# A new order of the chunk loop's work on four engines of a fused attention and expert kernel

## The diff under test

The order of the functions in the loop's lists on GpSimd, ScalarE, TensorE and VectorE; no function, lag, tile or semaphore changes. On GpSimd `shift` goes behind `dispatch_first`. On VectorE `seen_so_far`, `slots_of`, `norm_scale` and `probabilities` come ahead of `add_scores`, and `add_z`, `add_h1`, `weights_of`, `h1_stats`, `turn_p` and `swiglu_b` stand behind `row_max`.

```diff
-staged(pool, CHUNKS, [(dispatch_second, 7), (shift, 2), (dispatch_first, 6), (rstd, 4)], 4, CHUNKS)
+staged(pool, CHUNKS, [(dispatch_second, 7), (dispatch_first, 6), (shift, 2), (rstd, 4)], 4, CHUNKS)
-staged(act, CHUNKS, [(copy_first, 1), (q_copy, 0), (tt_copy, 7), (weight_exp, 6), (at_copy, 4), (copy_second, 1), (norm_ffn, 5), (swish_tanh, 6), (v_copy, 3), (xft_copy, 5), (twin, 5), (k_copy, 0), (exps, 2)], 4, CHUNKS)
+staged(act, CHUNKS, [(weight_exp, 6), (copy_first, 1), (q_copy, 0), (tt_copy, 7), (at_copy, 4), (norm_ffn, 5), (copy_second, 1), (v_copy, 3), (swish_tanh, 6), (xft_copy, 5), (twin, 5), (k_copy, 0), (exps, 2)], 4, CHUNKS)
-staged(pe, CHUNKS, [(q_proj, 0), (ac_first, 1), (turn_t, 7), (pv_first, 4), (pv_second, 4), (ranks, 6), (ac_second, 1), (z_products, 7), (v_proj, 3), (wo, 4), (xft, 5), (k_proj, 0), (first_products, 5)], 4, CHUNKS)
+staged(pe, CHUNKS, [(q_proj, 0), (ac_first, 1), (pv_first, 4), (turn_t, 7), (pv_second, 4), (ranks, 6), (ac_second, 1), (v_proj, 3), (z_products, 7), (wo, 4), (xft, 5), (k_proj, 0), (first_products, 5)], 4, CHUNKS)
-staged(dve, CHUNKS, [(best_two, 6), (norm_scale, 5), (one_hots, 6), (sum_exps, 3), (add_scores, 2), (row_max, 2), (slots_of, 6), (clip_gate, 6), (clip_up, 6), (add_z, 7), (probabilities, 3), (add_h1, 4), (seen_so_far, 6), (h1_stats, 4), (weights_of, 6), (swiglu_b, 6), (turn_p, 3)], 4, CHUNKS)
+staged(dve, CHUNKS, [(best_two, 6), (clip_gate, 6), (one_hots, 6), (sum_exps, 3), (seen_so_far, 6), (slots_of, 6), (norm_scale, 5), (probabilities, 3), (add_scores, 2), (clip_up, 6), (row_max, 2), (add_z, 7), (add_h1, 4), (weights_of, 6), (h1_stats, 4), (turn_p, 3), (swiglu_b, 6)], 4, CHUNKS)
```

## The program it belongs to

```python
h = norm * cos(conv(x) + bias)
# attention, per position, over 32 segments, 8 heads of 16
q, k, v = split(layernorm(h) @ Wqkv.T)
AC = einsum('ibnd,jbnd->ijbn', q + r_w_bias, k)
BD = rel_shift(einsum('ibnd,jnd->ijbn', q + r_r_bias, r_k))
p = softmax((AC + BD) * scale, axis=1)
h = h + layernorm(h) + einsum('ijbn,jbnd->ibnd', p, v) @ Wo
# experts
xf = layernorm(h)
z = swiglu(xf @ shared_w1 + shared_b1) @ shared_w2 + shared_b2
w, idx = top_k(softmax(xf @ gate_w + gate_b), 2)
h = h + z + sum_over_two(w * expert_idx(xf))
```

## Baseline

| | |
|---|---|
| time, median of 3 runs | 680.75 us (679.74 to 682.22) |
| the profiled execution's own time | 688.77 us |
| its span in the profile | 687.0 us |
| busy over the span: TensorE, VectorE, ScalarE, GpSimd | 489.6, 550.3, 422.9, 408.3 us |
| busy from 95 to 190 us (95 us): the same four | 76.45, 64.28, 54.02, 38.79 us |
| busy from 190 to 282 us (92 us) | 79.81, 89.38, 57.78, 60.27 us |
| busy from 282 to 375 us (93 us) | 80.02, 87.31, 50.79, 66.18 us |
| granted TensorE clock in these three stretches | 0.82, 0.93, 0.82 |
| VectorE's share of the chain that ended last | 46% |

### One profiled run, no edit

One profiled execution on the slowest core, in us unless ns is written; L12 is line 12 of the kernel. 1 busy time (PEld: TensorE's weight loads), 2 busy tenths in 40 slices (PEclk: granted clock), 3 DMA queues, 4 the chain that ended last, 5 costly groups with the idle time before them and its releaser, 6 DMA issues.

```text
span 687.0 us, 21205 instructions
## 1 busy us (share of the span) xinstructions
PE 489.6 (71%) x6370; PEld 368.1 (54%) x6370; DVE 550.3 (80%) x1995; ACT 422.9 (62%) x1133; POOL 408.3 (59%) x457
## 2 busy tenths in 40 slices
PE   4877574987979989898888533778787878688000
PEld 3665232665756767676777422656565656566000
DVE  2999205579989999989998663999999999788386
ACT  3588553475747657556445314878887787777353
POOL 3699502226866666676667750666666666567454
PEclk9999695699999999989768755999999999989555
DMA  4133221333333333333311632333333333232697
GB/s 127 49 105 106 64 91 69 101 102 105 108 114 108 115 114 112 110 102 116 125 49 49 195 92 52 93 95 92 92 92 89 89 91 92 81 86 64 185 333 235
DMA packets 90725, 73.62 MB, mean 107 GB/s; under 512 B 9631, under 2 KB 77727, under 8 KB 90527
## 3 DMA queue, kind: packets, MB, share of 16 engines
q1 hardware_dynamic: 71135, 49.50, 25.0%
q0 software_dynamic: 8832, 17.93, 7.7%
q10 hardware_dynamic: 10688, 5.25, 2.7%
HBM read 36.57 MB, written 36.07 MB: 106 GB/s over the span
## 4 chain that ended last, share of the span: by engine, by line
DVE 46%; PE 16%; issue 14%; DMA 12%; POOL 4%; ACT 3%; DVEq 2%; SPq 2%; ACTq 0%; POOLq 0%
DVE bdt L1326 7%; DMA BD<-bd_d 4%; DVE bdt L1317 4%; DVE bdt L1330 3%; DVE SS L1132 3%; PE ps L853 2%; DVE bdt L1323 2%; DVE small L1138 2%; DMA bdt<-ys_d 2%; DVE QVP L1154 2%; DVE W L1239 2%; DMA bd_d<-bdt 2%; PE ps L880 2%; DVE bdt L1325 2%; DVE small L1142 1%
## 5 line engine op out<-in xcount | busy, mean ns | idle before, releaser
L579 POOL DMA_INDIRECT ys_d<-bdt x144 | 139.3, 967 | 93.6 <-issue 48.5
L562 POOL DMA_INDIRECT xs_d<-bdt,small x128 | 129.4, 1011 | 38.6 <-issue 33.3
L733 ACT ACTIVATE bdt<-QVP 128x424 f32 x144 | 80.2, 557 | 47.5 <-issue 45.0
L550 POOL TENSOR_TENSOR SS<-SS,small 128x512 f32<-128x512 f32 x32 | 36.2, 1149 | 93.3 <-DVE small L1138 93.3
L977 PE MATMUL ps<-bdt 128*128 128x192 f32 x288 | 76.9, 350 | 0.0
L981 PE MATMUL ps<-W,bdt 128*96 128x128 f32 x144 | 45.6, 317 | 42.3 <-DVE bdt L1333 39.8
L642 ACT ACTIVATE bdt<-ps 128x512 f32<-128x512 f32 x64 | 34.7, 594 | 47.2 <-PE ps L853 47.2
L1132 DVE TENSOR_TENSOR SS<-bdt,BD 128x1024 f32<-128x1024 f32 x16 | 30.8, 1928 | 40.4 <-DMA BD<-bd_d 40.4
L986 PE MATMUL ps<-bdt 128*128 128x128 f32 x288 | 58.2, 284 | 0.1
L737 ACT ACTIVATE bdt<-bdt 128x96 f32<-128x96 f32 x144 | 51.8, 360 | 9.5 <-DVE bdt L1325 9.4
L981 PEld LDWEIGHTS ps<-W,bdt 128*96 128x96 f32 x144 | 18.1, 125 | 68.9 <-DVE bdt L1333 68.2
(11 more groups left out here) (212 smaller groups left out, 1382.9 us busy)
## 6 DMA issues: line engine op xcount, KB each, us to landing
bdt<-xs_d SPq DMA_DIRECT2D x144, 64.5 KB
bd_d<-bdt SPq DMA_DIRECT2D x16, 528.0 KB, 3.0
BD<-bd_d SPq DMA_DIRECT2D x32, 256.0 KB
bdt<-ys_d SPq DMA_DIRECT2D x32, 256.0 KB, 4.0
res_d<-bdt SPq DMA_DIRECT2D x32, 128.0 KB, 2.2
res<-res_d SPq DMA_DIRECT2D x16, 256.0 KB, 8.8
out<-bdt ACTq DMA_DIRECT2D x16, 256.0 KB, 4.1
ys_d<-bdt POOLq DMA_INDIRECT x144, 2.3
```

The costliest lines, as they stand in the source:

```text
L562: pool.indirect_dma_start(out=xs_d, out_offset=bass.IndirectOffsetOnAxis(ap=sl32[s].bitcast(I32)[:, k * TILES + t:k * TILES + t + 1], axis=0),
L579: pool.indirect_dma_start(out=ys_d, out_offset=bass.IndirectOffsetOnAxis(ap=place[s].bitcast(I32), axis=0), in_=ye[s], in_offset=None).the ...
L733: act.activation(mine[s], table[:, bass.ds(c, TW)], ACT.Copy).then_inc(mine_ready, 1)
```

## Forecast, written ahead of the run

VectorE's chain never rests in the full loop, but nearly full TensorE was taken to let through only 0.5 us a step: 12 x 0.5 = 6 us, so 680.75 - 6, about 675 us, range 668 to 683.

## Measured

Run time went up by 1.2%.

| | before | after |
|---|---|---|
| time, median | 681.49 us (4 runs) | 690.66 us (4 runs) |
| ratio after / before | | 1.0125, 95% interval 1.0095 to 1.0154 |
| the profiled execution's own time, its span | 688.77, 687.0 us | 687.66, 685.9 us |

The kernel became slower by about 9 us. The two profiled spans do not show the loss: the profiled execution of before took 7 us more than the median of before. Two of its steps took 19 us, and its part behind the last row maximum took 340.8 us (687.0 - 346.2) where all others here took 336 to 338. So the steps of the loop are compared one by one, and not the spans.

A forecast was written before the change was run, and what follows sets the result against it.

The forecast's parts named there:

- the slots' work: VectorE behind the row maximum: product 1.11 us and cast 0.58, expected some 0.25 and 0.2; about 1.2 us lost a step.
- 0.5 us of the 1.2: What nearly full TensorE was taken to let through per step of VectorE's freed time; over 12 steps, 6 us.
- the small addition of the weights: VectorE's addition of the routing weights, beside GpSimd's subtraction: some of the 1.2 us may come back there; no size given.
- only issues transfers: GpSimd during the scores' addition, where the slots' work was to move ahead; no cost was given for the issues.
- the slower side: Ranks' distance loses about 3 us, subtraction behind four dispatches; 1 us a step beyond what is freed gives 693 us; 0.20.
- The other half of that way: One-hots to slots on VectorE: the distance TensorE's ranks must fit into loses the addition and maximum, about 3 us.

## Afterwards

### Why the prediction was wrong

The prediction was 675 us, in a range of 668 to 683, with faster as the likeliest. The kernel took 690.66 us where the kernel before took 681.49, a ratio of 1.0125. The main cause: with GpSimd's subtraction behind the dispatches and VectorE's addition of the routing weights beside the subtraction, the two lists wait for each other in a circle, and each full step of the loop takes 17.7 us where it took 16.87.

**What was right: the slots' work was held up behind the maximum.** The product and the cast fell from 1.11 and 0.58 us to 0.29 and 0.17, so 1.2 us of VectorE's step was really lost there. With the slots and the running count moved ahead of the scores' addition and nothing else changed, the kernel took 678.17 us where the kernel before took 684.24: 6.1 us, the size forecast. That this size came out is luck, for the reason given for it did not hold there. The forecast let 0.5 us of the 1.2 through in a step because TensorE would hold the rest, and took the 0.5 from one wait of TensorE, 0.51 us in one step of the kernel before; its waits for the same VectorE instruction came to 10.6 us in six between 190 and 350 us. In the run with the slots alone moved 0.48 us a step did come through, but it was GpSimd that held the rest: VectorE waited 0.39 us in nine of ten steps for GpSimd's power of the normalisation, a small instruction behind the dispatches, and its product of the probabilities, beside the subtraction, took 0.33 us more.

**The step that failed: what else came to stand beside the subtraction.** The forecast said that some of the 1.2 us may come back in the small addition of the weights, and gave it no price. Its price was the main part of the result. That addition of 8 numbers in each partition took 0.28 us before and 1.4 to 2.7 us now, in every full step, and ended with GpSimd's subtraction each time (248.38 and 248.34 us in the step looked at). With that addition and the reciprocal behind it moved to another place in VectorE's list, the changed kernel took 676.80 us instead of some 690; the ratio to the kernel before is 0.9846.

The Trainium skill's page SBUF — State Buffer says, in the section Who interferes with whom, that `tensor_scalar`, `copy` and `cast` can enter modes that use VectorE's and GpSimd's shared port pair, that a VectorE instruction with two inputs in SBUF contends with a GpSimd instruction that reads SBUF, and that in such a mode whoever issues first has the pair for its whole instruction while the other is blocked. The traces agree as to which are held: the addition (one operand in SBUF) and the cast (0.58 us, then 0.17) went on to the subtraction's end, and the statistics and the additions with an operand in PSUM did not (0.87 and 0.69 us beside it). In which mode an instruction ran no run shows, and the order is not as plain: in five of eleven steps the addition began 0.55 to 0.60 us ahead of the subtraction's recorded start, beside the last dispatch, and was held all the same. A single operand in SBUF thus does not by itself make an instruction safe beside GpSimd.

**The second step that failed: GpSimd "only issues transfers" beside the scores' addition.** The issue itself was held: two of the four dispatches took 1.76 and 1.58 us instead of 0.96, and the four together 6.17 us instead of 4.77. The subtraction was now behind them on GpSimd, and started 1.7 us after the maximum was there. So the loop from slots to dispatches, subtraction, weights and the next slots was closed, and set every step at 17.7 us against 16.87 before: 0.86 us in ten steps, 8.6 of the 9.2 us measured. With the subtraction put back ahead of the first dispatch and all else as changed, the kernel took 677.53 us, 0.9856 of before: the other link of the loop, cut, gives the same. The forecast had named this order among its ways to the slower side, at 693 us, but as a wait by itself, without the addition that it would hold, and gave the slower side 0.20. The other half of that way, VectorE waiting for the ranks from TensorE, did not come: between 190 and 350 us the changed kernel shows no such wait.

**A plausible cause that was none.** ScalarE's new order (the exponential of the weights first) made TensorE wait for the copy of Q, 8.6 us in total between 190 and 350 us, and VectorE wait for the output projection, 5.5 us in six waits of 1.20 us at most. With ScalarE's old order put back the first went and the second fell to 1.5 us, and the kernel still took 690.60 us, as the addition took that much longer, up to 2.74 us. TensorE's lower granted clock (0.87 where it was 0.93, from 190 to 282 us) is no cause either: steps at 0.79 and at 0.90 took the same 17.7 us.

What limits the step once the loop is cut differs. With the slots alone moved, it is a second loop over GpSimd and VectorE: in nine of ten steps VectorE waited for GpSimd's power, and GpSimd's subtraction for VectorE's maximum, and eight steps took 16.34 to 16.40 us. With the weights moved away, VectorE waited for no other engine in four of ten steps, three of them in a row (189.42 to 236.81 us), and these took 15.8 us each; the six others took 16.2 to 17.7 us, with waits for TensorE of 7.0 us in all. There TensorE does hold part of what VectorE frees, as the forecast had it. What stays open is why TensorE is late in some steps and not in others, and by what exactly the addition is held: no run isolated it.

### What to carry to other kernels

Before an instruction is put beside GpSimd's work, ask of each one, small ones too, whether it has been seen beside it without being stretched; an instruction of eight numbers in each partition took up to 2.70 us here, beside a subtraction of 2.06. When a wait and a stretched duration add up to nearly the same from step to step (1.06 + 1.53, 0.42 + 2.15, 0 + 2.70 us), neither of their own causes is the limit: look for the event at which both end, and follow what that event waited for. A period that is the same to a tenth of a microsecond in every step (17.68 to 17.79 us), while the waits within it vary, points to a loop over two in-order lists; moving one member of it is a cheap test.

### What the runs showed of the hardware that was not expected

The issue of an indirect transfer by GpSimd is held up beside VectorE's instructions with two operands in SBUF. Elsewhere it mostly takes 0.96 us. With the slots alone moved, the scores' addition ended at 239.53 us, and the issue that began at 237.98 ended at 240.37; in the changed kernel the probabilities ended at 241.02 and the addition at 242.89, and the issues at 241.85 and 243.73. So it is in all six traces: from 160 to 370 us, 114 issues began within such a product or addition, more than 0.05 us behind its start, and every one ended 0.82 to 0.90 us after it, whenever it had begun (2.77 us was the longest). Issues that had begun 0.05 to 0.2 us ahead of it, as the one at 247.83 us in the kernel before with the probabilities from 247.95, took 0.95 to 1.09 us. That it is the reading of the slots from SBUF that is held fits these rows, but was not isolated.
